# Warm-up matmuls, four-column pieces and a reordered image start in a sign convolution with group averages

## The diff under test

Pieces are four columns wide and not seven, with loads four pieces behind the stores and not three. Two of a right side's last three pieces have semaphores of their own; when each has landed, TensorE does a matmul of 512 columns in float32 whose result nobody reads. The first two averages' matmuls on the left sums are issued ahead of both on the right sums. VectorE begins an image with the addition of step 0 before the comparison of step 2. The three loads of the constant taps are issued by ScalarE's queue and not by SyncE's.

```diff
-PIECES = 8
+PIECES = 14
 CW = SW // PIECES
-STORE_LEAD = 3
+STORE_LEAD = 4
+NEAR_END = (PIECES - 3, PIECES - 2)
...
-                landed = (left_loaded[i % ROUND] if side == 0 else edge_loaded if k == 0 else right_loaded)
+                landed = (left_loaded[i % ROUND] if side == 0 else edge_loaded if k == 0 else
+                          near_end[k] if k in NEAR_END else right_loaded)
...
-            for dh in range(TAPS):
-                rows = taps[H + dh * WORD:H + (dh + 1) * WORD, :, :]
-                src = kern_rows[dh:dh + 1, :].unsqueeze(0).to_broadcast([WORD, PERIOD, TC])
-                sp.dma_start(rows, src).then_inc(taps_loaded, 16)
...
+            act.wait_ge(taps_cleared, 2)
+            for dh in range(TAPS):
+                rows = taps[H + dh * WORD:H + (dh + 1) * WORD, :, :]
+                src = kern_rows[dh:dh + 1, :].unsqueeze(0).to_broadcast([WORD, PERIOD, TC])
+                act.dma_start(rows, src).then_inc(constant_taps_loaded, 16)
...
+            def side_averages(i, b, side):
                 first, end = BATCHES[b]
                 these = slice(first * PAIR, end * PAIR)
...
+                pe.wait_ge(sums_ready, i * SUMS + (GROUPS + PAIR * end if side else GROUPS))
+                average = nc.tensor.matmul(averages[b % 2][:, these],
+                                           averager[:, :].to_broadcast([H, H]),
+                                           sums[:, side, these],
+                                           start=side == 0, stop=side == SIDES - 1)
+                if side == SIDES - 1:
+                    average.then_inc(averages_ready, 1)
...
+            def first_averages(i, after_first):
+
+                if after_first:
                     pe.wait_ge(flags_ready, i * STEPS)
                 for side in range(SIDES):
...
+                    for b in range(LEAD):
+                        side_averages(i, b, side)
...
+            def exercise(i):
+
+                pe.wait_ge(flags_ready, i * STEPS)
+                for k in NEAR_END:
+                    pe.wait_ge(near_end[k], 16 * (i + 1))
+                    nc.tensor.matmul(averages[0][:, :], averager[:, :].to_broadcast([H, H]),
+                                     averager[:, :].to_broadcast([H, 512]), start=True, stop=True)
...
             def image(i, after_first=True):
-                for b in range(LEAD):
-                    batch_averages(i, b, after_first)
+                if after_first:
+                    exercise(i)
+                first_averages(i, after_first)
...
                 for s in range(LEAD):
                     flag(i, j, s)
-                for s in range(STEPS):
+                add(i, j, 0)
+                flag(i, j, LEAD)
+                for s in range(1, STEPS):
                     if s + LEAD < STEPS:
                         flag(i, j, s + LEAD)
                     add(i, j, s)
```

More of the change, by code:

```diff
@@ L87, in conv_preact @@
         edge_loaded = sem("edge_loaded")
+        near_end = {k: sem(f"near_end{k}") for k in NEAR_END}
         right_loaded = sem("right_loaded")
@@ L91, in conv_preact @@
         taps_loaded = sem("taps_loaded")
+        constant_taps_loaded = sem("constant_taps_loaded")
         averager_ready = sem("averager_ready")
@@ L287, in image @@
                                ).then_inc(edges_saved, 1)
-                act.wait_ge(right_loaded, 16 * (PIECES - 1) * (i + 1))
+                act.wait_ge(right_loaded, 16 * (PIECES - 1 - len(NEAR_END)) * (i + 1))
+                for k in NEAR_END:
+                    act.wait_ge(near_end[k], 16 * (i + 1))
                 act.wait_ge(edges_saved, i + 1)
                 side_sums(None, j, 1)
+            act.wait_ge(taps_cleared, 2)
[3 more added lines that the diff above has]
+                act.dma_start(rows, src).then_inc(constant_taps_loaded, 16)
             image(0, 0, 0, after_first=False)
@@ L301, in _, with batch_averages @@
             pe.wait_ge(pads_ready, 1)
-            def batch_averages(i, b, after_first):
+            def side_averages(i, b, side):
                 first, end = BATCHES[b]
                 these = slice(first * PAIR, end * PAIR)
[L306 to L310, removed]
+                pe.wait_ge(sums_ready, i * SUMS + (GROUPS + PAIR * end if side else GROUPS))
[5 more added lines that the diff above has]
+                    average.then_inc(averages_ready, 1)
+            def batch_averages(i, b):
+                pe.wait_ge(flags_ready, i * STEPS + BATCHES[b - 2][1])
+                for side in range(SIDES):
+                    side_averages(i, b, side)
+            def first_averages(i, after_first):
+                if after_first:
                     pe.wait_ge(flags_ready, i * STEPS)
                 for side in range(SIDES):
[L313 to L317, removed]
+                    for b in range(LEAD):
+                        side_averages(i, b, side)
             def channel(sums_to, moving, g, c, side):
@@ L356, in image @@
                         if first == s + LEAD:
-                            batch_averages(i, b, after_first)
+                            batch_averages(i, b)
             image(0, after_first=False)
@@ L366, in _ @@
             nc.vector.memset(taps[:, PERIOD // 2:, :], 0.0).then_inc(taps_cleared, 1)
-            dve.wait_ge(taps_loaded, 16 * (PERIOD + 2 + TAPS))
+            dve.wait_ge(taps_loaded, 16 * (PERIOD + 2))
+            dve.wait_ge(constant_taps_loaded, 16 * TAPS)
             nc.vector.tensor_scalar(taps[:, :, :], taps[:, :, :], 0.0, 4.0,
```

## The program it belongs to

```python
def _gn(v, G=32, eps=1e-5):
    ...
    m = jnp.mean(g, axis=(1, 2, 4), keepdims=True)
    s = jnp.var(g, axis=(1, 2, 4), keepdims=True)
    return ((g - m) / jnp.sqrt(s + eps)).reshape(v.shape)
xq = ste_sign(x)          # x >= 0 -> 1, else -1
kq = ste_sign(kernel)     # (3, 3, 256, 1)
out = conv_general_dilated(xq, rhs, window_strides=(1, 1), padding='SAME', feature_group_count=C, ...)
x = x + _L0_conv_ref(_gn(x), L0_conv_kernel)
```

## The kernel as it stood

| what | value |
|---|---|
| time, median of 3 (lowest, highest) | 1461.83 us (1459.7, 1467.74) |
| the profiled execution: time, span | 1458.88 us, 1456.9 us |
| busy: TensorE, VectorE, ScalarE, GpSimd | 65%, 73%, 40%, 48% |
| mean granted TensorE clock | 0.835 |
| one comparison (L401), one addition (L410) | 1097 ns, 1080 ns |
| moved by the DMA queues | 443.65 MB, mean 305 GB/s |
| packets of the data queue (q1) | 69960, 439.93 MB, 81.4% of 16 engines' span |

### One profiled run, no edit

The page is one execution under the profiler, slowest core; times in us unless marked ns, Lnnn a source line. Parts: engine busy times, 40 slices in busy tenths (PEclk is TensorE's granted clock), DMA queues, the critical chain, the costliest instruction groups (busy, mean ns, idle before and its releaser), DMA issues.

```text
span 1456.9 us, 57506 instructions
## 1 busy us (share of the span) xinstructions
PE 950.5 (65%) x25216; PEld 916.1 (63%) x25216; DVE 1064.6 (73%) x1033; ACT 589.2 (40%) x2081; POOL 694.3 (48%) x549
## 2 busy tenths in 40 slices
PE   0274766678576776767667587675857767576673
PEld 0274765667576765766667587674747656576663
DVE  3296895869779595885959679595867949578593
ACT  0861544534145442424544244454414544233400
POOL 2762555525455452555526255462535535255460
PEclk9998897968879797986979778698977979788796
DMA  7929789696997969699697988969699796978745
GB/s 204 419 94 378 311 316 379 234 367 261 384 345 274 373 237 363 278 371 379 213 367 270 355 331 320 379 227 391 256 361 352 271 383 216 384 246 292 242 154 202
DMA packets 70204, 443.65 MB, mean 305 GB/s; under 512 B 8344, under 2 KB 8344, under 8 KB 69960
## 3 DMA queue, kind: packets, MB, share of 16 engines
q1 hardware_dynamic: 69960, 439.93, 81.4%
HBM read 234.37 MB, written 205.52 MB: 302 GB/s over the span
## 4 chain that ended last, share of the span: by engine, by line
DMA 42%; PE 23%; DVE 17%; issue 12%; ACT 3%; SPq 2%; DVEq 0%; ACTq 0%
DMA out_dram<-slots 31%; PE conv L325 18%; DMA slots<-x_dram 11%; DVE flags L401 9%; DVE slots L410 8%; PE averages L313 5%; ACT slots L274 3%; SPq L144 1%; SPq L175 1%; SPq L149 0%; DVE bands L366 0%; DVEq L407 0%; DVEq L60 0%; SPq L181 0%; DVEq L396 0%
## 5 line engine op out<-in xcount | busy, mean ns | idle before, releaser
L325 PE MATMUL conv<-flags,bands 124*128 124x56 fp8e4 (+1 forms) x24576 | 869.9, 199 | 304.9 <-issue 207.4
L325 PEld LDWEIGHTS conv<-flags,bands 124*128 124x128 fp8e4 x24576 | 838.8, 104 | 337.7 <-issue 335.3
L250 POOL TENSOR_TENSOR bands<-pattern,word_mask 124x672 int32<-124x672 int32 x528 | 686.6, 1338 | 726.9 <-PE conv L325 696.4
L274 ACT ACTIVATE slots<-slots 112x448 f32<-112x448 f32 x1024 | 573.5, 563 | 672.1 <-DMA slots<-x_dram 661.0
L401 DVE TENSOR_TENSOR flags<-slots,averages 112x912 fp8e4<-112x912 f32 x512 | 560.8, 1097 | 257.4 <-PE averages L313 257.2
L410 DVE TENSOR_TENSOR slots<-slots,conv 112x896 f32<-112x896 f32 x512 | 552.7, 1080 | 88.9 <-PE conv L325 86.2
L313 PE MATMUL averages<-sums,averager 112*112 112x2 f32 (+2 forms) x640 | 117.7, 288 | 178.4 <-ACT slots L274 168.9
L313 PEld LDWEIGHTS averages<-sums,averager 112*112 112x112 f32 x640 | 107.5, 244 | 179.8 <-issue 176.3
L274 ACT ACTIVATION_READ_ACCUMULATOR slots<-slots 112x1 f32 x1024 | 192.4, 188 | 0.0
L285 ACT COPY slots<-slots 112x256 f32<-112x256 f32 x16 | 6.5, 405 | 116.3 <-DMA slots<-x_dram 116.2
L369 DVE TENSOR_SCALAR bands<-bands 124x6144 f32<-124x6144 f32 x1 | 3.4, 3359 | 22.7 <-DMA bands<-kern_dram 22.7
(11 more groups left out here) (15 smaller groups left out, 2.3 us busy)
## 6 DMA issues: line engine op xcount, KB each, us to landing
slots<-x_dram SPq DMA_DIRECT2D x240, 896.0 KB, 10.5
out_dram<-slots SPq DMA_DIRECT2D x256, 784.0 KB, 11.5
slots<-x_dram SPq DMA_DIRECT2D x16, 784.0 KB, 11.5
bands<-kern_dram SPq DMA_DIRECT2D x6, 126.0 KB
bands<-kern_dram SPq DMA_DIRECT2D x3, 96.0 KB
bands<-kern_dram SPq DMA_DIRECT2D x2, 84.0 KB
bands<-kern_dram SPq DMA_DIRECT2D x2, 42.0 KB
```

The source lines that it names most:

```text
L250: nc.gpsimd.tensor_tensor(dst, src, msk, ALU.mult).then_inc(bands_ready, 1)
L274: nc.scalar.activation(here, here, ACT.Copy, accum_out=sums[:, side, g:g + 1]).then_inc(sums_ready, 1)
L325: product = nc.tensor.matmul(sums_to[:, lo:hi], bands[:, at:at + FULL], moving[:, lo + off:hi + off], start=dw == 1, stop=dw == 2)
```

## On the chip

Faster: a run takes 3.2% less time than it did.

The changed kernel takes 1415.16 us (median of four runs, 1412.2 to 1434.36) against 1460.76 us; the ratio is 0.9676, 95% interval 0.9626 to 0.9726. The profiled execution took 1413.65 us, with a span of 1411.6 us. The ratio goes by executions in the faster of the chip's two states, which leaves out the one of 1434.36 us. 1417 us was forecast, so the size is right. The experiments show that it came for the most part from another part of the change than the prediction put it on.

What follows compares the result with a forecast made beforehand. The ring from right side's landing through last left addition, stores and next load was taken to bound the kernel; the terms were summed as about 3 us in each of 15 images, 45 us, giving 1417 us, range 1378 to 1452.

Steps and rivals of the forecast that it cites:

- the ring: Image cycle: right side's landing to last left addition, 46 us, then storing and next load, 39; cutting the 46 shortens it.
- the period: Time an image takes, read from the edge copies between 59.8 and 1332.3 us: 84.8 us.
- the useless matmuls wake the clock and give back 3 us an image: After the wait TensorE runs at 0.50 clock; about six slow steps cost some 5 us, mean given back 3 us.
- the pieces were put at zero: In the 39 us of stores and loads, shorter end transfers against packets shrinking from 7 to 4 KB: zero together.
- The strongest way to the other side: Clock stays low, smaller packets cost 10% of 39 us, some 4 us an image: 1507 us; slower overall had 0.11.
- The left sums' averages ahead of the wait: At an image's start, half of 0.92 us of averages leaves the path: 0.5 us.
- The addition before the comparison: At an image's start, VectorE's addition fills a gap of a few tenths of a microsecond.
- The earlier start: At the kernel's start, transfers begin 1 us earlier, which helps once.

## Review

### Why the time was forecast right, and for the wrong reason

**The main cause is the smaller pieces, and about half of what they give is the smaller transfers as such.** Cutting pieces from seven columns to four, with loads four behind and nothing else of the change, took the kernel from 1459.1 to 1431.2 us, 0.980 of its time (interval 0.974 to 0.987); everything but the smaller pieces took it to 0.9956 only, and all together to 0.9676. With seven-column pieces kept, and each transfer merely cut in two (packets of 4,096 and 3,072 bytes in place of 7,168), the time went from 0.9956 to 0.9815. No run separates the size of a packet from that of its transfer.

What changed on the chip with the transfers is how long TensorE waits for its own program. In every kernel with 7,168-byte packets its convolution matmuls stood idle from "issue" for 207 to 215 us (three kernels), in every one with smaller packets for 142 to 167 us (five kernels). These stops end 1.2 to 1.6 us after a packet of the instruction queue arrives. That packet takes about 0.96 us beside either size of data packet, but starts about 0.4 us ahead of the stop beside large ones and 0.6 to 0.8 us ahead beside small ones. The packet shares the DMA engines with the data, whose share is near 1.0 for most of an image; that it waits there behind data is the likely reason, and not shown.

The Trainium skill's page "Runtime: NRT & Kernel Launch", section "Instruction fetch mechanics", says that an engine's program comes in blocks of 16 KiB, 256 instructions, through a DMA queue of its own, and that crossing into the next block is mostly hidden. The trace agrees on the block (210 packets of 16,384 bytes) and not on the hiding: 90 to 109 stops a run, 1.5 to 1.9 us on average. The skill's page "DMA: Bandwidth & Descriptors", section "Queues, rings and completion order", says that a DMA engine takes turns among its queues packet by packet, where a packet is typically 9 to 17 descriptors. The earlier instruction packets beside smaller transfers do not contradict it, but no run here shows the turns themselves, nor how many of the packets that the profile counts make up one of the page's. A packet of the profile took 307 ns on average before and 176 ns after. The stops within a step became 0.36 us shorter (1.94 to 1.58 us), which is nearly three of these differences of 131 ns: an estimate, since the trace has no time at which a block was asked for.

**The reading of the ring held.** The prediction said that the time from a right side's landing to the last left addition is what counts, since the other transfers of that stretch end early. That part fell from 45.9 to 43.1 us, and the period from 86.5 to 84.4 us in the steady images. The prediction's 3 us for each of 15 images is 2.7 us by the edge copies, one each image, that it read the period from. It took the period itself too short, 84.8 us: the last edge copy comes 28 us ahead of its landing.

**The step that failed: the useless matmuls wake the clock and give back 3 us an image.** Without them the kernel still took 1422 us against 1415, with the same period of 84.4 us in the traces. In one image looked at closely, the granted clock stayed at 0.50 while they ran and just after, and the first two steps took 2.40 and 2.38 us (1.49 us at full clock). Over 14 images the low clock held for a mean of 16.3 us of the stretch with them and for 13.9 us without. In 4 of 15 images the clock did go up as the matmuls ended, and fell again a few microseconds later. That a step is slower at the low clock is plain (2.26 us against 1.44); that this work would lift the clock was assumed, and the trace before had no row for it. By medians 0.5% is theirs, by the ratios 1.3% (0.5 to 2.1%, an estimate from the two intervals); the runs leave open which, and in what way other than the clock.

**The step that failed in the other direction: the pieces were put at zero.** They were judged on the stretch of stores and loads, and there zero was about right (40.6 us before, 41.3 after). The strongest way to the other side, that the clock stays low and smaller packets cost 10% of that stretch, came true in its first half and not in its second: 1.7 times as many packets took 1191 us in place of 1186. What the pieces changed was on another engine. The row that pointed to it was on the page before: of 305 us idle ahead of the convolution, 207 us from "issue", and "issue" 12% of the chain (which it still has after). The prediction priced the slow steps by their clock and left out the stops between them. So a term of 3 us that was mostly absent and a term of zero that was mostly the gain added up to the right time, which is luck. The sum itself was loose as well: 3 us, half a microsecond and a few tenths were named for each image, some 3.8 us or 57 us in 15 images, and 3 us or 45 us were taken.

**Small terms.** The left sums' averages ahead of the wait: half a microsecond forecast, 0.43 measured (landing to first comparison, 2.37 to 1.94 us). The addition before the comparison: a few tenths an image forecast; with VectorE's old order back alone the kernel took 1414.5 us, so an effect of that size, some 5 us in all, is neither shown nor excluded. The earlier start: 1 us forecast for transfers issued sooner; the first edge copy came 4 us sooner, with VectorE's first use of the taps at 21.1 us in place of 26.8, but the pieces alone brought none of it (60.8 us against 59.8), so it goes with the constant taps on the other queue.

**What stays open.** The half of the pieces' gain that two transfers a piece do not bring (0.9815 against 0.9676) isn't explained. Nor is it settled how a stop turns into time. Most of the stops removed lie in the right half of an image (139 to 73 us over the run when each transfer was cut in two, 130 to 78 us with the pieces alone), which is not in the ring except at the run's end: there, from the last landing on, these two kernels are 3.7 and 2.8 us shorter. In the left half, which is in the ring, the stops fell by 0.8 us an image with the pieces alone (4.9 to 4.1 us), half of the 1.7 us by which that stretch became shorter; the low clock held for less of it too, 16.2 us against 19.2. When each transfer was cut in two they fell by 0.2 us only, where the stretch became 1.1 us shorter. One further link is seen, in one kernel: with the rest of the change and seven-column pieces, the first image of a loop round began late, as TensorE waited up to 6.9 us for its program at the loop's top. The waits of that kernel (who <- for what: us in total, times, longest):

```profile
PE averages L372 <- issue: 26.1, 4, 6.9
```

There the first comparison began 2.9 to 5.0 us after the landing in images 4, 7, 10 and 13, and 1.9 us after it in the others; with two transfers a piece only image 13 was late. That a right half that ends sooner leaves time to load the program before the landing fits this, and is not shown. It is no part of the gain of the pieces alone: in the kernel before and in that one every image's first comparison began 2.4 us after its landing.

### What to carry to other kernels

When an engine with a long unrolled program is idle from "issue" while the DMA engines are full, look whether its restarts follow packets of the instruction queue; if they do, smaller data transfers can shorten the stops, and in this kernel packets of 4 KB cost the data queue almost nothing (1191 us against 1186). Price work that is to wake TensorE's clock only from a row where such work did wake it. And test a sum by leaving its terms out one at a time: a right total does not show that its terms are right.

### What was not expected of the hardware

- Waiting for its program cost TensorE most of 142 to 215 us of idle time in these kernels, with 3.44 MB in 210 packets, 0.9% of the DMA engines' time.
- The data queue's time hardly depended on packet size: 307 ns for 7,168 bytes, 176 ns for 4,096, both about 23 bytes a nanosecond.
- About 4 us of fp32 matmuls ahead of the landing left TensorE's clock at 0.50 in 11 of 15 images of the kernel after; in the other 4 it rose and fell again.
